# The low-rank input turned by a DMA transpose, and its two products placed in two row groups

## What was changed

The low-rank product of tile i-2 moves out of `ffn` into a function of its own, which stands at the head of round i, ahead of the scores. a is held twice side by side, so X0 has two copies of xa in 32 columns. VectorE copies them as bf16 into a zeroed 128 x 128 buffer, in groups of 32 columns of which column 16 is one (for the bias). SyncE issues a DMA transpose of that buffer into xaT, where rows 0 to 31 and rows 32 to 63 then each hold xa. The first product with B reads rows 0 to 31, the second rows 32 to 63; before, both read 128 rows with a masked xaT. The last two tiles are turned on VectorE, through four 32 x 32 transposes.

```diff
             for i in range(NB):
+                if 0 <= i - 2:
+                    low_rank(t, i - 2)
                 if i + 1 < NB:
                     scores(t, i + 1)
                 if 0 <= i - 2 and i < NB - 2:
...
             for i in range(NB - 4, NB):
+                if i >= NB - 2:
+                    low_rank(t, i)
                 ffn(t, i)
...
-        def ffn(t, i):
+        def low_rank(t, i):
             o = (i % 2) * 1024
             t.wait_ge(h2_tr[i % 2], 16 * (i // 2 + 1))
...
-                t.wait_ge(xa_ev, i + 1)
+                if i < NB - 2:
+                    t.wait_ge(xa_tr[i % 2], 16 * (i // 2 + 1))
+                else:
+                    t.wait_ge(xa_ev, i - NB + 3)
                 for hh in range(h0, h1):
-                    mm = t.matmul(out=ffn_bank(i, hh), lhsT=xaT[:, (i % 2) * 128:(i % 2 + 1) * 128],
-                                  rhs=B4[:, hh * 512:(hh + 1) * 512], start=False, stop=True)
+                    mm = t.matmul(out=ffn_bank(i, hh), lhsT=xaT[32 * hh:32 * hh + 32, (i % 2) * 128:(i % 2 + 1) * 128],
+                                  rhs=B4[32 * hh:32 * hh + 32, hh * 512:(hh + 1) * 512], start=False, stop=True,
+                                  tile_position=(32 * hh, 0))
                 mm.then_inc(ff_d, 1)
...
         def xa_evac(v, i):
             v.wait_ge(xp_d, i + 1)
             if i >= 2:
-                v.wait_ge(xa_ev, i - 1)
-            xt = xq[:, (i % 2) * 32:(i % 2 + 1) * 32]
-            v.transpose(out=xt, in_=X0[:, 0:32]).then_inc(xq_d, 1)
+                v.wait_ge(xa_tr[i % 2], 16 * (i // 2))
+            v.tensor_copy(out=xq[:, (i % 2) * 128:(i % 2) * 128 + 64].rearrange("p (g r) -> p g r", g=2)[:, :, 0:16],
+                          in_=X0[:, 0:32].rearrange("p (g r) -> p g r", g=2)).then_inc(xq_d, 1)
...
             v.bn_stats(out=sB(i, 6, 12), in_=values_pair(i)[:, 512:1024]).then_inc(ob_d, 1)
+            if 0 <= i - 1 < NB - 2:
+                xa_evac(v, i - 1)
             v.wait_ge(ob_d, i + 1)
...
                     for p, (lo, hi) in enumerate(pieces(j)):
+                        if p:
+                            xa_turn(sp, i - 1)
                         sp.wait_ge(exp_d, CP[j] + p + 1)
...
                     x_load(sp, i + 1)
+                if i + 1 >= NB or NPC[i + 1] == 1:
+                    xa_turn(sp, i - 1)
...
+        def xa_turn(sp, j):
+            if not 0 <= j < NB - 2:
+                return
+            sp.wait_ge(xq_d, j + 1)
+            if j >= 2:
+                sp.wait_ge(ff_d, j - 1)
+            sp.dma_start(out=xaT[:, (j % 2) * 128:(j % 2 + 1) * 128].rearrange("p (c j) -> p c j", c=1),
+                         in_=xq[:, (j % 2) * 128:(j % 2 + 1) * 128], transpose=True).then_inc(xa_tr[j % 2], 16)
```

More of the change, by code:

```diff
@@ L171, in build_nc @@
     kk = np.arange(128)[None, :]
-    mo_h = nc.inline_tensor(np.concatenate([np.where(kk <= qq, 0.0, NEGBIG), (qq // 32 == kk // 32) | (qq == 16), qq == 16],
-                                           axis=1).astype(np.float32), "mo_h").ap()
+    mask_h = nc.inline_tensor(np.where(kk <= qq, 0.0, NEGBIG).astype(np.float32), "mask_h").ap()
     with ExitStack() as ctx:
@@ L217, in build_nc @@
         xr = sb("xr", 4 * 1024, F32)
-        mo = sb("mo_s", 257, F32)
-        mask, bmask, one16 = mo[:, 0:128], mo[:, 128:256], mo[:, 256:257]
-        xq = sb("xq", 2 * 32, F32)
+        mask = sb("mask_s", 128, F32)
+        xq = sb("xq", 2 * 128, BF16)
         a_bf = sb("a_bf", 256, BF16)
@@ L261, in build_nc @@
         cst_ld, fb_ld, bo_ld = sem("cst_ld"), sem("fb_ld"), sem("bo_ld")
-        kh_ld = [sem(f"kh_ld{i}") for i in range(4)]
         qh_ld = [sem(f"qh_ld{i}") for i in range(4)]
@@ L288, in build_nc @@
         h2_tr = [sem(f"h2_tr{i}") for i in range(2)]
+        xa_tr = [sem(f"xa_tr{i}") for i in range(2)]
         pt_tr = [[sem(f"pt_tr{i}{p}") for p in range(2)] for i in range(2)]
@@ L582, in ffn @@
             mm.then_inc(xp_d, 1)
+        def ffn(t, i):
+            o = (i % 2) * 1024
             if i == NB - 4:
@@ L601, in ffn @@
                                  rhs=W[:, dc * 1024 + hh * 512:dc * 1024 + (hh + 1) * 512], start=(dc == 0), stop=False)
-                t.wait_ge(xa_ev, i + 1)
+                if i < NB - 2:
+                    t.wait_ge(xa_tr[i % 2], 16 * (i // 2 + 1))
+                else:
+                    t.wait_ge(xa_ev, i - NB + 3)
                 for hh in range(h0, h1):
-                    mm = t.matmul(out=ffn_bank(i, hh), lhsT=xaT[:, (i % 2) * 128:(i % 2 + 1) * 128],
-                                  rhs=B4[:, hh * 512:(hh + 1) * 512], start=False, stop=True)
+                    mm = t.matmul(out=ffn_bank(i, hh), lhsT=xaT[32 * hh:32 * hh + 32, (i % 2) * 128:(i % 2 + 1) * 128],
+                                  rhs=B4[32 * hh:32 * hh + 32, hh * 512:(hh + 1) * 512], start=False, stop=True,
+                                  tile_position=(32 * hh, 0))
                 mm.then_inc(ff_d, 1)
         def vector_prog(v):
-            v.memset(a_bf[:], 0.0).then_inc(bias_d, 1)
+            v.memset(xq[:], 0.0).then_inc(bias_d, 1)
             for i in range(4):
@@ L616, in vector_prog @@
             v.wait_ge(bias_d, 1)
-            v.tensor_copy(out=a_bf.ap().rearrange("p (dc r) -> p dc r", r=32)[:, :, 0:16],
-                          in_=a_f.rearrange("p (dc r) -> p dc r", r=16)).then_inc(bias_d, 1)
+            v.memset(xq.ap().rearrange("p (i g r) -> p i g r", i=2, g=4)[:, :, 0:2, 16:17], 1.0)
+            v.tensor_copy(out=a_bf.ap().rearrange("p (dc g r) -> p dc g r", g=2, r=16),
+                          in_=a_f.rearrange("p (dc r) -> p dc r", r=16).unsqueeze(2).to_broadcast([128, 8, 2, 16])).then_inc(bias_d, 1)
             v.tensor_copy(out=bqb[:], in_=bcol[:, 0:8]).then_inc(bias_d, 1)
@@ L651, in vector_prog @@
             for i in range(NB):
-                first = i + 1 >= NB or BORD[i + 1][1] < 5
-                early = first or NCH[i + 1] <= (4 if BORD[i - 1][1] < 4 else 3)
-                here = i >= 2 and i < NB - 2
                 if 0 <= i - 1:
                     attn_stats(v, i - 1)
-                    if first and here:
-                        xa_evac(v, i - 2)
                     attn_out(v, i - 1)
-                    if early and not first and here:
-                        xa_evac(v, i - 2)
                     attn_out2(v, i - 1)
                 if i + 1 < NB:
-                    row_max(v, i + 1, i - 2 if here and not early else None)
-                if here:
+                    row_max(v, i + 1)
+                if i >= 2 and i < NB - 2:
                     ffn_out(v, i - 2)
             attn_stats(v, NB - 1)
-            xa_evac(v, NB - 4)
             attn_out(v, NB - 1)
             attn_out2(v, NB - 1)
-            xa_evac(v, NB - 3)
             ffn_stats(v, NB - 4)
-            xa_evac(v, NB - 2)
+            xa_last(v, NB - 2)
             ffn_sum(v, NB - 4)
             ffn_stats(v, NB - 3)
-            xa_evac(v, NB - 1)
+            xa_last(v, NB - 1)
             ffn_sum(v, NB - 3)
@@ L729, in vector_a @@
             elif kind == "S":
-                row_max(v, a, None)
+                row_max(v, a)
             elif kind == "C" and c == 0 and a % 2:
@@ L796, in vector_a, with row_max @@
                                 scalar1=MAGIC, scalar2=7.0, op0=ALU.subtract, op1=ALU.min).then_inc(fw_d, 1)
-        def row_max(v, i, xa):
+        def row_max(v, i):
             seq, tile = BORD[i]
@@ L801, in row_max @@
                 wd = min(512, 128 * (tile + 1) - 512 * c)
-                if c == NCH[i] - (1 if NCH[i] > 5 else 2) and xa is not None:
-                    xa_evac(v, xa)
                 v.wait_ge(abs_d, CS[i] + c + 1)
@@ L806, in row_max @@
                     dg = SA[:, tile * 128:(tile + 1) * 128]
-                    v.tensor_add(out=dg, in0=dg, in1=mask).then_inc(mk_d, 1)
+                    v.tensor_add(out=dg, in0=dg, in1=mask[:]).then_inc(mk_d, 1)
                     v.wait_ge(mk_d, i + 1)
@@ L822, in xa_evac, with xa_last @@
             if i >= 2:
-                v.wait_ge(xa_ev, i - 1)
-            xt = xq[:, (i % 2) * 32:(i % 2 + 1) * 32]
-            v.transpose(out=xt, in_=X0[:, 0:32]).then_inc(xq_d, 1)
-            v.wait_ge(xq_d, i + 1)
[L827 to L832, removed]
+                v.wait_ge(xa_tr[i % 2], 16 * (i // 2))
+            v.tensor_copy(out=xq[:, (i % 2) * 128:(i % 2) * 128 + 64].rearrange("p (g r) -> p g r", g=2)[:, :, 0:16],
+                          in_=X0[:, 0:32].rearrange("p (g r) -> p g r", g=2)).then_inc(xq_d, 1)
+        def xa_last(v, i):
+            v.wait_ge(xp_d, i + 1)
+            v.wait_ge(exp_d, CP[NB])
+            if i == NB - 1:
+                v.wait_ge(xa_ev, 1)
+            for b in range(4):
+                r = v.transpose(out=SA[0:32, 32 * b:32 * b + 32], in_=X0[32 * b:32 * b + 32, 0:32])
+            r.then_inc(xq_d, 1)
+            v.wait_ge(xq_d, i + 1)
+            v.wait_ge(ff_d, i - 1)
```

(11 more changed lines are left out.)

## What the kernel has to compute

```python
x = x + layernorm(attention(layernorm(x)))        # causal, |scores|, softmax, output projection
h2 = layernorm(x)
w = simulate_quantize_int4(kernel)                # 1024 x 1024
y = h2 @ w + bias
lora = (h2 @ a) @ b                               # a: 1024 x 16, b: 16 x 1024
x = x + layernorm(y + lora)
```

## The kernel as it stood

| what | before |
|---|---|
| median time | 1711.96 us |
| the profiled execution's own time | 1711.67 us |
| span of its slowest core | 1710.1 us |
| TensorE busy (PE) | 1678.8 us, 98% |
| VectorE busy (DVE) | 989.1 us, 58% |
| ScalarE busy (ACT) | 659.0 us, 39% |
| GpSimd busy (POOL) | 315.4 us, 18% |
| chain that ended last | PE 97%, DMA 1%, issue 1% |
| granted TensorE clock | 0.997 |
| mean DMA traffic | 151 GB/s |

### One profiled run, no edit

One profiled execution on the slowest core, in us unless ns is written; L12 is line 12 of the kernel. 1 busy time (PEld: TensorE's weight loads), 2 busy tenths in 40 slices (PEclk: granted clock), 3 DMA queues, 4 the chain that ended last, 5 costly groups with the idle time before them and its releaser, 6 DMA issues.

```text
span 1710.1 us, 27512 instructions; the slowest of 8 cores (1707.7 to 1710.1 us)
## 1 busy us (share of the span) xinstructions
PE 1678.8 (98%) x8388; PEld 786.3 (46%) x8555; DVE 989.1 (58%) x1835; ACT 659.0 (39%) x859; POOL 315.4 (18%) x950
## 2 busy tenths in 40 slices
PE   6999999999999999999999999999999999999997
PEld 2544444444444444444444444444444444444443
DVE  3767775555413455555565666676666665554555
ACT  3643333333213343333343434444443343433351
POOL 0431111111000111121212222222222212111112
PEclk9999999999999999999999999999999999999999
DMA  9888889795231344554455565677654445434332
GB/s 297 275 225 231 213 232 250 208 256 149 63 105 35 70 99 130 134 127 123 122 141 121 127 175 134 187 208 216 174 126 118 123 123 124 116 94 109 98 89 84
DMA packets 347235, 257.69 MB, mean 151 GB/s; under 512 B 271633, under 2 KB 304785, under 8 KB 342994
## 3 DMA queue, kind: packets, MB, share of 16 engines
q1 hardware_dynamic: 301298, 177.52, 43.0%
q10 hardware_dynamic: 45792, 78.40, 13.7%
HBM read 122.70 MB, written 67.11 MB: 111 GB/s over the span
## 4 chain that ended last, share of the span: by engine, by line
PE 97%; DMA 1%; issue 1%; DVE 0%; ACT 0%; SPq 0%; ACTq 0%; POOL 0%; DVEq 0%; POOLq 0%
PE S L546 26%; PE O L568 26%; PE S L467 13%; PE F L600 12%; PE F L503 6%; PE O L503 6%; PE F L604 2%; DMA wst<-wk 1%; PE F L568 1%; PE F L489 1%; PE O L489 1%; PE X L580 1%; PE F L359 0%; PE O L359 0%; PE S L359 0%
## 5 line engine op out<-in xcount | busy, mean ns | idle before, releaser
L546 PE MATMUL S<-hT,Gq 128*128 128x512 bf16 (+3 forms) x2203 | 450.5, 360 | 1.9
L568 PE MATMUL O<-V,PT 128*128 128x512 bf16 x2012 | 449.8, 379 | 2.0
L1031 ACT ACTIVATE SA<-S,cq 128x512 f32<-128x512 f32 (+3 forms) x288 | 186.1, 651 | 504.9 <-PE S L546 480.7
L546 PEld LDWEIGHTS S<-hT,Gq 128*128 128x128 bf16 x2240 | 215.1, 98 | 237.6
L568 PEld LDWEIGHTS O<-V,PT 128*128 128x128 bf16 x2048 | 200.2, 98 | 242.0 <-issue 1.2
L467 PE MATMUL S<-hT,M 128*128 128x512 bf16 x1002 | 229.2, 379 | 1.2
L600 PE MATMUL F<-W,h2T 128*128 128x512 bf16 x936 | 214.4, 379 | 2.7 <-DVE xr L869 0.4
L809 DVE TENSOR_REDUCE st<-SA 128x1 f32<-128x512 f32 (+3 forms) x288 | 175.0, 633 | 64.0 <-ACT SA L1031 57.3
L1040 ACT ACTIVATE P<-SA,st 128x1280 bf16<-128x1280 f32 (+13 forms) x104 | 142.3, 1369 | 70.2 <-DVE st L818 64.5
L467 PEld LDWEIGHTS S<-hT,M 128*128 128x128 bf16 x1024 | 99.9, 98 | 119.6 <-issue 0.3
L978 ACT ACTIVATE h<-xr,stA 128x1024 bf16<-128x1024 f32 x56 | 69.4, 1240 | 219.1 <-DVE junk L744 207.9
(11 more groups left out here) (141 smaller groups left out, 1353.0 us busy)
## 6 DMA issues: line engine op xcount, KB each, us to landing
xr<-x SPq DMA_DIRECT2D x124, 512.0 KB, 4.7
y<-xr ACTq DMA_DIRECT2D x63, 512.0 KB, 2.7
Gq<-g_scr SPq DMA_DIRECT2D x63, 256.0 KB, 2.9
g_scr<-Gst ACTq DMA_DIRECT2D x60, 256.0 KB, 3.3
h_scr<-hT SPq DMA_DIRECT2D x8, 1024.0 KB, 7.8
v_scr<-V ACTq DMA_DIRECT2D x8, 1024.0 KB, 8.8
hT<-h_scr ACTq DMA_DIRECT2D x8, 1024.0 KB, 5.1
V<-v_scr ACTq DMA_DIRECT2D x8, 1024.0 KB, 7.0
```

Of the source, the lines that this page charges most:

```text
L546: mm = t.matmul(out=SR[(j + 2) % 3][:, 0:wd], lhsT=gq(i)[:, dc * 128:(dc + 1) * 128], rhs=hT[:, sl * 4096 + dc * 512:sl * 4096 + dc * 512 ...
L568: mm = t.matmul(out=values_pair(i)[:, hh * 512:(hh + 1) * 512], lhsT=PT[:, (i % 2) * 4096 + blk * 128:(i % 2) * 4096 + (blk + 1) * 128], r ...
L1031: s.activation(out=SA[:, c * 512:c * 512 + wd], in_=SR[(j + 2) % 3][:, 0:wd], func=AF.Abs, bias=cq[:, seq * 32 + tile:seq * 32 + tile + 1] ...
```

## On the chip

The edit cost 1.4% of the run time.

The changed kernel takes 1735.88 us (median of 4 runs, 1733.48 to 1736.69) where the kernel before, on the same chip, takes 1712.08. The ratio is 1.0136, with a 95% interval of 1.0123 to 1.0149: slower by 1.4%, some 24 us. In the changed kernel row 48 of B is zero (the bias lies in row 16 alone), so its second product adds no bias to the second half of the columns; the instructions and their sizes are not touched by that.

The account below looks back on a forecast made before the run. TensorE sets the time (busy 98% of the span, 97% of the chain of waits). About 11 us saved on the pairs less 6 us of new waits makes 5 us less: 1706 us, between 1698 and 1714.

Parts of the forecast that it names:

- The pair of products would be 0.18 us shorter, 11 us in all: Two products with B, each round: side by side, 0.25 us instead of 0.43, in 63 pairs about 11 us less.
- h2T would come late at the head of short rounds: Low-rank product at a round's head: h2T lands at 1151.0, round begins at 1150.46, a 0.5 us wait, short rounds only.
- xa would come late in three or four rounds of each sequence, and head and xa together would cost 6 us: B's products: xa there 5.5 us after the head, needed at 4.1, shortest round waits 1.4; with h2T 3 us per sequence.
- The other side, 1718 us: Strongest opposing case, B's products: row groups run one after the other, nothing saved, 6 us waits remain; slower given 0.16.

## Afterwards

### Why the prediction was wrong

The prediction said 1706 us from a gain of 11 us less waits of 6 us (1712 - 5 is 1707, a slip of 1 us). The kernel takes 1735.88 us where it took 1712.08.

The main cause: xa now goes through a DMA transpose that TensorE must wait for. With the low-rank product at the head of the round and VectorE turning xa as before, the kernel took 1718.3 us beside 1713.4 (ratio 1.0032). With the DMA turn in its place, and the products on all 128 rows, it took 1737.5 us (1.0143). The way through the DMA thus costs about 19 us, of the 24 that the whole change costs. On the slowest core of the changed kernel this is 13.4 us of waiting at B's products and 3.6 us for the last softmax weights, with 9.4 us of work at half the clock behind the waits, which cost another 4.7.

- *The pair of products would be 0.18 us shorter, 11 us in all.* This step failed. The two products with B do start 3 ns apart. But a product on 32 rows among products on 128 rows has its weight load exposed: 0.312 us into the pair and 0.317 out of it, where each step took 0.216. With the step behind it, the gain is 0.006 us a round, 0.4 us in all. The forecast read only the distance from the pair to the next product (0.43 us) and not the one from the product before it, and gave the weight loads no term. The row groups alone, in the kernel before, gave 1712.9 us beside 1713.4, a ratio of 0.9995 (0.9984 to 1.0007).
- The Trainium skill says in "TensorEngine Tiling (Array Packing)", section "Key Properties", that changing the tiling mode drains the engine. The trace agrees in so far as each side of the pair costs 0.1 us more; that the drain is the reason for the late load is not shown.
- *h2T would come late at the head of short rounds.* Right, and small: 1.6 to 2.8 us by core in the changed kernel. In the short round for which a wait of 0.5 us was forecast, 0.4 us was measured with the low-rank product at the head and VectorE's turn.
- *xa would come late in three or four rounds of each sequence, and head and xa together would cost 6 us.* This step failed by its landing time. That the shortest round would wait was right (1.4 us was forecast, 2.2 measured on the slowest core), but by other terms: the copy ended 0.7 us earlier than forecast, and the transpose took 4.5 us to land instead of 3.1. In all, xa alone cost 7.4 to 13.4 us by core. The forecast took 3.1 us for the landing everywhere, from the transposes of h2. On the slowest core it is 2.2 to 2.7 us in 41 rounds and 6.3 us in the median, up to 8.0, in the 21 with another transfer beside it, so that rounds with time to spare waited too. With 3.1 us everywhere the waits for xa would, as an estimate from these landings, have been 2.4 us on each core, and with 2.3 us next to nothing. The forecast also took the copy to come 2.2 us after the head in every round; behind a tile with little work it came after up to 4.9, which used up the spare time.
- *What it did not see.* SyncE issues its DMAs in the order of its program, and the forecast had no term for what stands behind xa's turn there. xa's turn stands between the two pieces of the last tile's softmax weights and waits for values that TensorE makes until just before it needs the second piece: a wait of 3.6 to 3.9 us on every core, and half the clock behind it on seven of eight. Moving this one DMA behind the pieces brought the kernel from a ratio of 1.0136 to 1.0107, and that wait and the half clock behind it were gone from the trace.
- *The other side, 1718 us.* It named the right sign, and no gain from the pair, but for a reason that did not hold: the two products do not run one after the other. Its waits of 6 us were too small, and it left out the clock.

What stays open: the move to the head with VectorE's turn costs 5 us, of which the trace of the fastest execution shows 4, in the rounds that wait for h2T and for the attention output; and why xa's transpose lands late beside another transfer. SyncE's order is not the cause at B's products, since each transpose is issued within 0.16 us of its copy; but no run kept the other transfers away.

### What to carry to other kernels

Where a change frees an engine that is off the critical path and puts a DMA on that path, look at the DMA's longest landing and at the transfers beside it, not at the median, and at everything that the issuing engine must issue behind it. For a few small products among large ones, read the distance from the product ahead to the product behind: two products side by side won only 0.4 us here, where 11 were forecast, because a weight load that had been hidden stood open on each side. A short idle time of TensorE can cost more than itself, since the clock may fall behind it: 4.7 us on the slowest core here.

### What the runs showed of the hardware

The two products on 32 rows started 3 ns apart, and the weight loads at both borders of the pair stood open: 0.312 and 0.317 us from start to start instead of 0.216. The Trainium skill, in "TensorE: Matmul & The Clock Gate", section "Part 3: Packing small matmuls — row/col tiling", tells of starts about 4 ns apart; the trace agrees. It gives a speedup of 3.07 for four such tiles, which no run here shows.

A DMA transpose of one 128 x 128 block of 2-byte numbers landed 2.2 us after its issue began at best. Where 1 MB was asked for on another queue within 0.7 us before or after the start of that issue, it took 5.7 to 8.0 us on the slowest core.

After idle times of TensorE of 3 to 4 us most cores of the changed kernel ran 3.4 or 6.8 us at 1.2 GHz; after some of about 2 us a core did so, after others it did not.
